# Focused queries, keys and values in fp16 products of two parts each, and three moves at the borders of the expert steps

## The chip, the cores and the metric

The kernel runs on one core of one Trainium2 chip. TensorE (PE) multiplies matrices and turns tiles by a product with the identity; VectorE (DVE), ScalarE (ACT) and GpSimd (POOL) do the elementwise work; SyncE (SP) issues most transfers. Each engine works through its own list of instructions in order, and semaphores make one wait for another. The metric is the time of one execution in microseconds (us) on the device.

## What is computed

Two decoder layers over one sequence of 2048 rows of 256 numbers, each with a self-attention, a cross-attention to 1601 rows of context and a feed-forward part. The change lies where layer 0 ends (a mixture of experts, two of eight for each row) and layer 1 begins (a linear attention with focused queries and keys). Cut to that:

```python
# end of layer 0: top 2 of 8 experts
logits = x @ gate_w.T
topk_vals, topk_idx = top_k(logits, 2)
weights = one_hot-spread softmax(topk_vals)
x = x + sum over e of weights[:, e] * (layernorm(x) @ weight[e])
# layer 1, attention: 16 heads of 16
qkv = layernorm(x) @ w_qkv.T
q = norm_last(relu(q) + 1e-6); k = norm_last(relu(k) + 1e-6)
q = norm_last(q ** 3); k = norm_last(k ** 3)
kv = einsum('bhnd,bhne->bhde', k, v)
z = 1 / (einsum('bhnd,bhd->bhn', q, k.sum(axis=2)) + 1e-6)
out = einsum('bhnd,bhde,bhn->bhne', q, kv, z)
```

## The kernel before

The 2048 rows are 16 tiles of 128 rows; `x` (in the trace `x_res`) holds them all in on-chip memory. The program is a row of blocks, one for each stage, with a barrier of all engines between two blocks. The function of interest is `projection_experts_queries`: it does the output projection of layer 0's cross-attention, the experts, and layer 1's queries, keys and values. Its neighbour behind it is `linear_attention`.

Inside the block each engine has a loop over steps n = 0 to 21. In step n three tiles are under way: tile n + 6 is projected (until n = 9), tile n goes through the experts (until n = 15), and tile f = n - 6 is focused, that is, normalised and multiplied into queries, keys and values (from n = 6). A step's order is written out by hand on every engine:

- PE: the first quarter of the experts, the turn of projected and focused rows (`turn_pair`), the second quarter, the queries and keys of tile f (`queries`), the turn of the next expert rows, the third quarter, the projection, the logits, the last quarter, the values (`values`), and the key-value product of an earlier tile (`outer`). An expert quarter is six fp16 passes of 512 columns, since rows and expert weights are already split in two fp16 parts. From n = 15 on the turn of the next focused tile (f + 1) stands behind the queries of tile f.
- ScalarE: the turned rows are copied out of the accumulator memory into `pxo` (`copy_pair`), the expert results with weights (`pscaled`, in `weigh`), the split of expert rows (`prepare`), squares (`squared`), the normalised focused rows `pxf` (`focused_rows`), the exponent of the gate (`exponent`), and the values into a ring (`value`).
- VectorE: the sums of expert results into `x_res` (`accumulate`), statistics, the ReLU of queries and keys into `pfa` (`relu`), cubes and their sums (`third`), and a string of small instructions that forms the gate's mixture `pmix` (`mixture`).
- GpSimd: the rest of the expert sums (`gather`, `add`), the query cubes into `q_rows` (`query_cubes`), the key shares `pk` (`key_shares`), and two additions of bias rows (`biased`, `plus`; the second until f = 12).

Queries, keys and values are fp32 products of `pxo` (turned fp32 rows) with `w_qkv`. Queries are made turned, two halves of 128 columns; keys and values are 256 columns each. An fp32 product appears as two records in the trace.

Some waits that matter: PE's second expert quarter of step n + 1 waits for ScalarE's `weigh(n, 3)`, which stands behind `exponent(n + 1)` on ScalarE, and that waits for VectorE's `mixture(n + 1)`. PE's third quarter waits for VectorE's `accumulate(n, 0)`. In step 15 ScalarE loads the square-root table ahead of tile 10's focused rows. At the start of `linear_attention` PE runs three products of no use (`idle_products`) and VectorE builds a block-diagonal matrix `lbd`, which the first real products (L2228) need.

## Time and profile before

| | us |
|---|---|
| runs shown: median (lowest to highest) | 1656.85 (1654.17 to 1657.5) |
| the profiled execution, its own time | 1654.85 |
| span of the profiled execution, first to last instruction | 1653.1 |
| PE busy, share of the span | 1588.1, 96% |
| VectorE busy | 1480.7, 90% |
| ScalarE busy | 1317.2, 80% |
| GpSimd busy | 421.0, 25% |

The shares are means over stages that have different limits. Busy PE is not PE at its peak: records of matmuls overlap, so a pass's cost is read from the distance of starts. The self- and cross-attention of layer 0 fill the span to about 1250 us; the block of projection, experts and queries follows, to 1428 us; then come the linear attention, layer 1's cross-attention and its feed-forward part. Rows in brackets at the end of a line are idle time ahead of an instruction and what ended it.

### The profile page before, as it was taken

How to read it: one execution, taken by the hardware profiler on the slowest of the kernel's cores; microseconds unless marked ns; L12 is line 12 of the kernel's file. 1: busy time of each engine (PE TensorE's matmuls, PEld its weight loads, DVE VectorE, ACT ScalarE, POOL GpSimd, SP SyncE). 2: the span in 40 equal slices, each digit the busy share in tenths (PEclk: the TensorE clock that was granted, in tenths of full speed). 3: DMA queues.
4: the chain of work that ended last, by engine and by line, in shares of the span. 5: the costliest groups of instructions: out<-in, count | busy, mean ns of one | idle time of the engine just before them, and what ended most of it. 6: DMA issues, size and time to landing. Idle time of an engine off the chain costs nothing. (4 is left out here: it accounts for less than half of the span.)

```text
span 1653.1 us, 36744 instructions
## 1 busy us (share of the span) xinstructions
PE 1588.1 (96%) x14562; PEld 645.4 (39%) x14562; DVE 1480.7 (90%) x2156; ACT 1317.2 (80%) x2566; POOL 421.0 (25%) x675
## 2 busy tenths in 40 slices
PE   7999999999999999999999999999998999989997
PEld 4542222232223232223322222222224676867873
DVE  7899999989999999988999999999975787688876
ACT  5519999879988989898899999999995565555544
POOL 6800100212222412301310111111003455553302
PEclk9999999999999999999999999999999999999999
DMA  5000010001110211110220101101002000024561
GB/s 150 14 13 14 15 14 14 14 14 21 33 14 14 44 22 14 27 21 14 82 61 14 27 14 20 21 14 27 8 8 90 1 2 1 1 38 94 99 104 52
DMA packets 148027, 52.35 MB, mean 32 GB/s; under 512 B 137424, under 2 KB 146128, under 8 KB 147600
## 3 DMA queue, kind: packets, MB, share of 16 engines
q1 hardware_dynamic: 147152, 48.62, 14.6%
q8 instruction: 116, 1.90, 0.5%
q10 hardware_dynamic: 704, 1.38, 0.2%
q14 instruction: 55, 0.45, 0.1%
HBM read 14.07 MB, written 2.10 MB: 10 GB/s over the span
## 5 line engine op out<-in xcount | busy, mean ns | idle before, releaser
L968 DVE TENSOR_REDUCE mxp<-ps_m 128x2 f32<-128x1024 f32 (+2 forms) x928 | 1049.0, 1195 | 41.4 <-PE ps_m L747 40.0
L897 ACT ACTIVATE work<-ps_s 128x512 f32<-128x512 f32 x1856 | 1001.9, 597 | 76.0 <-PE ps_s L771 49.1
L797 PE MATMUL ps_av<-work,vst 128*32 128x256 f32 x7424 | 592.8, 391 | 14.7 <-ACT avs L904 12.3
L771 PE MATMUL ps_s<-qb,k_stack 50*128 50x512 f16 x1856 | 565.6, 382 | 0.5 <-ACT v_rows L915 0.3
L747 PE MATMUL ps_m<-k_stack,qa 48*128 48x512 f16 (+1 forms) x2048 | 534.3, 358 | 2.2 <-PEq L1123 0.5
L797 PEld LDWEIGHTS ps_av<-work,vst 128*32 128x32 f32 x7424 | 147.0, 108 | 383.1 <-ACT work L897 321.2
L771 PEld LDWEIGHTS ps_s<-qb,k_stack 50*128 50x128 f16 x1856 | 119.6, 94 | 378.6 <-ACT work L897 321.7
L747 PEld LDWEIGHTS ps_m<-k_stack,qa 48*128 48x128 f16 x2048 | 108.2, 93 | 21.3 <-DVE mxp L968 14.6
L616 POOL TENSOR_SCALAR mtmp<-negm 128x16 f32<-128x16 f32 x32 | 8.2, 256 | 390.3 <-DVE negm L973 390.2
L602 POOL COPY vst<-v_rows 128x1024 f32<-128x1024 f32 (+1 forms) x32 | 30.6, 957 | 141.5 <-PE ps_av L797 141.4
L682 POOL TENSOR_TENSOR q_rows<-avs,rc 128x256 f32<-128x256 f32 x31 | 19.2, 619 | 173.2 <-DVE rc L979 173.2
L1652 PE MATMUL pbank<-k_stack,pxh 128*128 128x512 f16 x128 | 48.5, 379 | 2.5 <-DVE x_res L2020 1.6
L2584 PE MATMUL ops_o<-k_stack,opht 128*128 128x192 f16 (+1 forms) x195 | 48.0, 246 | 1.7 <-DVE x_res L2767 1.7
L2752 DVE TENSOR_TENSOR opl<-opn,oph 128x1024 f16<-128x1024 f32 (+1 forms) x32 | 32.3, 1045 | 19.1 <-ACT oph L2671 16.1
L1653 PE MATMUL pbank<-k_stack,pxh 128*128 128x512 f16 x128 | 48.5, 379 | 0.0
L1106 POOL CAST qnat<-q_rows 128x256 f16<-128x256 f32 x60 | 22.2, 399 | 102.0 <-issue 52.2
L2586 PE MATMUL ops_o<-k_stack,oplt 128*128 128x192 f16 (+1 forms) x195 | 47.9, 246 | 0.0
L2585 PE MATMUL ops_o<-rows_l,opht 128*128 128x192 f16 (+1 forms) x195 | 47.9, 246 | 0.0
L2656 ACT ACTIVATE oqh<-ops_x,near 128x128 f16<-128x128 f32 x30 | 9.4, 364 | 42.2 <-PE ops_x L2551 42.2
L1857 ACT ACTIVATE pscaled<-pbank,pmix 128x256 f32<-128x256 f32 x64 | 26.7, 469 | 16.3 <-PE pbank L1656 13.8
L1656 PE MATMUL pbank<-k_stack,pxl 128*128 128x512 f16 x128 | 38.1, 379 | 0.1
L2664 ACT ACTIVATE opn<-ops_s,onm 128x1024 f32<-128x1024 f32 (+1 forms) x32 | 29.4, 925 | 10.1 <-DVE onm L2746 9.8
(449 smaller groups left out, 1998.0 us busy)
## 6 DMA issues: line engine op xcount, KB each, us to landing
x_res<-in_x SPq DMA_DIRECT2D x4, 512.0 KB, 9.3
w_experts<-in_w_experts SPq DMA_DIRECT2D x1, 2048.0 KB, 8.1
out<-x_res SPq DMA_DIRECT2D x8, 256.0 KB, 2.1
v_rows<-in_ctx_c SPq DMA_DIRECT2D x1, 1664.0 KB, 7.6
work<-in_ctx_t SPq DMA_DIRECT2D x1, 1456.0 KB, 13.7
...
```

Source lines behind the costliest of these rows:

```text
L747: m = pe.matmul(ps_m[:, b, e, col:col + width], qa[n % 3][e * HALF:e * HALF + MAXROWS, a, j, :], STACKS[g][e * HALF:e * HALF + MAXROWS, gr ...
L771: pe.matmul(ps_s[:, bank, :], STACKS[part(n)][rows, group(n) * PAIRS + j, t * P:t * P + P], qb[n % 2][rows, :, j, :], start=True, stop=Tru ...
L797: m = pe.matmul(ps_av[32 * h:32 * h + 32, cols], vst[n % 2][:, t, h, :], pbuf[(tau[n] + t) % 2][:, h, cols], start=(t == 0 and half == 0), ...
L897: a.activation(pbuf[g % 2][:, h, :], ps_s[:, b, :], ACT.Exp, scale=factor).then_inc(s["exp"], 1)
L968: v.tensor_reduce(dst, src, AX.X, ALU.max).then_inc(s["mred"], 1)
L1652: pe.matmul(bank[i % 2][:, :], xh[n % 2][:, k, :], weh[:, k, cols], start=(k == 0), stop=False)
L1653: pe.matmul(bank[i % 2][:, :], xh[n % 2][:, k, :], wel[:, k, cols], start=False, stop=False)
L1656: m = pe.matmul(bank[i % 2][:, :], xl[n % 2][:, k, :], weh[:, k, cols], start=False, stop=(k == 1))
L2584: pe.matmul(att(n), pht[n % 2][0:r, t, :], vh[0:r, t, :], start=(t == 0), stop=False)
L2585: pe.matmul(att(n), pht[n % 2][0:r, t, :], vl[0:r, t, :], start=False, stop=False)
L2586: m = pe.matmul(att(n), plt[n % 2][0:r, t, :], vh[0:r, t, :], start=False, stop=(t == TM - 1))
L2752: v.tensor_tensor(pl[:, PIECES[k]], pn[n % 2][:, PIECES[k]], ph[:, PIECES[k]], ALU.subtract).then_inc(s["pl"], 1)
```

## The change

The focused rows and the weights `w_qkv` are each split into two fp16 parts, high and low, and a product becomes three: high by high, high by low, low by high.

The rows: ScalarE makes the normalised rows `pxf` in fp32 as before, then casts them into the high part of `pxs` (two buffers of two parts); GpSimd subtracts that from `pxf` and gives the low part (`low_rows`). PE turns both parts in fp16 (four turns in place of two) into the same accumulator memory, read as fp16, and ScalarE copies them into `pxq`. In the steps that also project a tile, `copy_pair` is now two copies.

The weights: VectorE finds the largest absolute weight (step 1), PE spreads it over the partitions (steps 2 and 3), VectorE forms a power of two as scale, ScalarE writes the scaled high part `pwqh` (step 4) and VectorE the low part `pwql` (step 5). The epsilon of the ReLU is scaled with it (`keps`), and the values are scaled back as ScalarE copies them.

The three moves: ScalarE's load of the square-root table goes behind tile 9's squares; PE runs two idle products in its last step of the block; and in `linear_attention` GpSimd's additions of bias wait until VectorE has built its first matrices.

```diff
+        wqh, wql = (sb(f"pwq{k}", [P, 2, 3 * D], F16) for k in "hl")
+        xs, xq = [sb(f"pxs{p}", [P, 2, D], F16) for p in range(2)], [sb(f"pxq{p}", [P, 4, P], F16) for p in range(2)]
...
+        def halves(c):
+            return lane(c)[:, 2:4, :].bitcast(F16).rearrange("p a (b n) -> p (a b) n", b=2)
...
+            def low_rows(f):
+                g.wait_ge(s["xh"], f + 1)
+                g.tensor_tensor(xs[f % 2][:, 1, :], xf[f % 2][:, :], xs[f % 2][:, 0, :], ALU.subtract).then_inc(s["xs"], 1)
...
+                if n >= T - 1 and focused(n + 1) is not None:
+                    low_rows(focused(n + 1))
                 if f == T - 1:
                     key_shares(f)
                     query_cubes(f)
                 elif f is not None:
                     query_cubes(f)
                     key_shares(f)
+                if n < T - 1 and focused(n + 1) is not None:
+                    low_rows(focused(n + 1))
                 if n < T:
                     add(n)
...
             def queries(f, c):
                 if f == 0:
-                    pe.wait_ge(loads[0], 16 * len(loads[1]))
+                    pe.wait_ge(s["whigh"], 1)
+                    pe.wait_ge(s["wlow"], 2)
...
+            def three_products(out, c, cols):
                 for k in range(2):
-                    m = pe.matmul(query_bank(c)[:, D:2 * D], xo[c % 2][:, 2 + k, :], w[:, k, D:2 * D], start=(k == 0), stop=(k == 1))
-                m.then_inc(s["qk"], 1)
+                    pe.matmul(out, xq[c % 2][:, k, :], wqh[:, k, cols], start=(k == 0), stop=False)
+                    pe.matmul(out, xq[c % 2][:, k, :], wql[:, k, cols], start=False, stop=False)
+                    m = pe.matmul(out, xq[c % 2][:, 2 + k, :], wqh[:, k, cols], start=False, stop=(k == 1))
+                return m
...
-                        m = pe.matmul(out[:, j * P:j * P + P], w[:, k, j * P:j * P + P], xo[c % 2][:, 2 + k, :],
-                                      start=(k == 0), stop=(k == 1))
+                        pe.matmul(part_of, wqh[:, k, cols], xq[c % 2][:, k, :], start=(k == 0), stop=False)
+                        pe.matmul(part_of, wqh[:, k, cols], xq[c % 2][:, 2 + k, :], start=False, stop=False)
+                        m = pe.matmul(part_of, wql[:, k, cols], xq[c % 2][:, k, :], start=False, stop=(k == 1))
...
                     if f is not None:
-                        pe.wait_ge(s["xf"], f + 1)
-                    turn_pair(c, None if t is None else qf[:, t, :], None if f is None else xf[f % 2])
+                        pe.wait_ge(s["xs"], f + 1)
+                    turn_pair(c, None if t is None else qf[:, t, :], None if f is None else xs[f % 2])
...
+                if n == T + LAG:
+                    idle_products(pe, turn_wf[:, 0:2, :].rearrange("p a b -> p (a b)"), ident[:, :], w[:, 0, 0:D], 2)
...
-                e.copy(xo[c % 2][:, lo:hi, :], lane(c)[:, lo:hi, :]).then_inc(s["copied_wf"], 1)
+                if lo == 0:
+                    m = e.copy(xo[c % 2][:, 0:2 if c >= PAIRS else 4, :], lane(c)[:, 0:2 if c >= PAIRS else 4, :])
+                if hi == 4 and c >= PAIRS:
+                    m = e.copy(xq[c % 2][:, :, :], halves(c))
+                m.then_inc(s["copied_wf"], 1)
...
                 e.activation(xf[f % 2][:, :], x[:, f, :], ACT.Identity, bias=fnmr[:, f:f + 1], scale=frstd[:, f:f + 1]).then_inc(s["xf"], 1)
+                e.wait_ge(s["xf"], f + 1)
+                e.copy(xs[f % 2][:, 0, :], xf[f % 2][:, :]).then_inc(s["xh"], 1)
...
-                if n == T - 1:
-                    e.activation(warm[:, :], gain[:, :], ACT.Sqrt)
...
+                if n == 4:
+                    e.wait_ge(s["wpow"], POWER)
+                    e.activation(wqh[:, :, :], w[:, :, :], ACT.Copy, scale=kscale[:, 0:1]).then_inc(s["whigh"], 1)
                 if n + 1 < T:
                     exponent(n + 1)
+                if n == T - 1:
+                    e.activation(warm[:, :], gain[:, :], ACT.Sqrt)
...
+            def weight_powers(n):
+                if n == 1:
+                    v.wait_ge(loads[0], 16 * len(loads[1]))
+                    w_power(v.tensor_reduce(kpeak[:, :], w[:, :, :], AX.XY, ALU.max, apply_absolute_value=True))
+                if n == 2:
+                    v.wait_ge(s["wmade"], 1)
+                    w_power(v.tensor_reduce(ktop[:, :], ps_top, AX.X, ALU.max))
+                    w_power.wait()
+                    w_power(v.tensor_scalar(kdiag[:, :], ident[0:1, 0:1], ktop[:, :], None, ALU.mult))
+                if n == 3:
+                    v.wait_ge(s["wmade"], 2)
+                    w_power(v.tensor_copy(kbound[:, :], ps_all))
+                    w_power.wait()
+                    power_scale(v, w_power, kbound[:, :], kfloor[:, :], kscale[:, :], kback[:, :])
+                    assert w_power.n == POWER, w_power.n
+                    v.tensor_scalar(keps[:, :], kscale[:, :], EPS_FOCUS, None, ALU.mult).then_inc(s["wlow"], 1)
+                if n == 5:
+                    v.wait_ge(s["whigh"], 1)
+                    v.scalar_tensor_tensor(wql[:, :, :], w[:, :, :], kscale[:, 0:1], wqh[:, :, :], ALU.mult, ALU.subtract).then_inc(s["wlow"], 1)
...
                     whole(accumulate(n, 2))
                     if f is None:
                         residual(t, 2)
+                    if n == 5:
+                        weight_powers(n)
                     if n + 1 < T:
                         whole(mixture(n + 1))
+                    if n < 5:
+                        weight_powers(n)
...
             g.memset(ot[:, :, 0:S + 2:S + 1], 0.0).then_inc(s["pad"], 1)
+            g.wait_ge(s["tap1"], 1)
             for n in range(HELD, T):
                 g.tensor_tensor(x[:, n, :], x[:, n, :], bias[:, :], ALU.add).then_inc(s["bias"], 1)
```

In the rows of the order a name ahead of `<-` is what is written, the names behind it what is read. GpSimd in steps 16 and 17 before, from the cubes of tile 10 to the key shares of tile 11 (`pk`), with the addition of bias to `x_res` between them:

```order
L1576 TENSOR_TENSOR q_rows<-psquare0,pfa0 128x256
L1568 TENSOR_TENSOR pk2<-pcube0,prs0 128x256
L1580 TENSOR_TENSOR x_res<-x_res,b1_proj 128x256
L1576 TENSOR_TENSOR q_rows<-psquare1,pfa1 128x256
L1568 TENSOR_TENSOR pk3<-pcube1,prs1 128x256
```

The same stretch now:

```order
L1590 TENSOR_TENSOR pxs1<-pxf1,pxs1 128x256
L1586 TENSOR_TENSOR q_rows<-psquare0,pfa0 128x256
L1578 TENSOR_TENSOR pk2<-pcube0,prs0 128x256
L1594 TENSOR_TENSOR x_res<-x_res,b1_proj 128x256
L1590 TENSOR_TENSOR pxs0<-pxf0,pxs0 128x256
L1586 TENSOR_TENSOR q_rows<-psquare1,pfa1 128x256
L1578 TENSOR_TENSOR pk3<-pcube1,prs1 128x256
```

The low part of tile 11 (`pxs1`) stands ahead of tile 10's cubes, and that of tile 12 behind tile 10's addition.

ScalarE in the same two steps before, from tile 11's rows to tile 11's squares:

```order
L1836 ACTIVATE pxf1<-x_res,pfnmr,pfrstd 128x256
...
L1817 COPY pxo0<-pturn_wf 128x256
L1867 ACTIVATE psquare0<-pfa0 128x512
L1879 COPY pv2<-pbank2 128x2x128
L1836 ACTIVATE pxf0<-x_res,pfnmr,pfrstd 128x256
L1817 COPY pxo1<-pturn_e 128x256
L1867 ACTIVATE psquare1<-pfa1 128x512
```

and now:

```order
L1888 ACTIVATE pxf1<-x_res,pfnmr,pfrstd 128x256
L1890 CAST pxs1<-pxf1 128x256
...
L1868 COPY pxq0<-pturn_wf 128x512
L1921 ACTIVATE psquare0<-pfa0 128x512
L1933 ACTIVATE pv2<-pbank2,pkback 128x2x128
L1888 ACTIVATE pxf0<-x_res,pfnmr,pfrstd 128x256
L1890 CAST pxs0<-pxf0 128x256
L1868 COPY pxq1<-pturn_e 128x512
L1921 ACTIVATE psquare1<-pfa1 128x512
```

The cast of a tile's rows stands behind them; the squares of tile f stand behind the copy of tile f + 1, as they did.

VectorE where step 1 passes into step 2, before: the last instructions of tile 2's mixture (`pmix0`), then tile 2's first expert sum into `x_res`:

```order
L2000 TENSOR_SCALAR pwa<-iota8,ppair,pw1 128x8
L2003 TENSOR_SCALAR pwb<-iota8,ppair,pw2 128x8
L2008 TENSOR_TENSOR pmix0<-pwa,pwb 128x8
L2016 SCALAR_TENSOR_TENSOR x_res<-pbank0,pmix0,x_res 128x256
L2020 SCALAR_TENSOR_TENSOR x_res<-pbank0,pmix0,x_res 128x256
```

and now:

```order
L2058 TENSOR_SCALAR pwa<-iota8,ppair,pw1 128x8
L2061 TENSOR_SCALAR pwb<-iota8,ppair,pw2 128x8
L2066 TENSOR_TENSOR pmix0<-pwa,pwb 128x8
L2118 TENSOR_REDUCE pkpeak<-w1_qkv 128x1
L2074 SCALAR_TENSOR_TENSOR x_res<-pbank0,pmix0,x_res 128x256
L2078 SCALAR_TENSOR_TENSOR x_res<-pbank0,pmix0,x_res 128x256
```

The maximum over the weights stands between the mixture and the sum.

## Rows read from the trace of the kernel before

**Rows 1.** Windows: start:end, length; busy PE, PEld, DVE, ACT, POOL (instructions); clock.

```profile
1309.50:1350.20 40.70, 39.89 (x225) 27.87 (x226) 33.69 (x115) 25.09 (x59) 22.80 (x32) 1.00 0.00 1
1350.20:1395.40 45.20, 45.20 (x262) 31.13 (x261) 37.49 (x131) 28.13 (x67) 26.28 (x36) 1.00 0.01 1
1428.70:1433.00 4.30, 4.22 (x17) 3.69 (x18) 1.56 (x7) 0.00 (x0) 2.14 (x4) 0.60 0.02 4
```

**Rows 2.** Timeline (start, busy us, instruction, [idle before, releaser]): VectorE's ReLU, tiles 2, 5, 7.

```profile
1333.61 0.69 DVE L2037 TENSOR_SCALAR pfa<-pbank 128x512 f32<-128x512 f32 x1 [0.45 <-PE pbank L1673]
...
1362.68 0.69 DVE L2037 TENSOR_SCALAR pfa<-pbank 128x512 f32<-128x512 f32 x1 [0.20 <-PE pbank L1673]
...
1380.77 0.69 DVE L2037 TENSOR_SCALAR pfa<-pbank 128x512 f32<-128x512 f32 x1 [0.63 <-PE pbank L1673]
```

**Rows 3.** Timeline of PE in step 14: queries, keys, next instruction.

```profile
1387.85 1.05 PE L1679 MATMUL pbank<-pxo,w_qkv 128*128 128x128 f32 x8
1388.74 1.03 PE L1673 MATMUL pbank<-w_qkv,pxo 128*128 128x256 f32 x4
1389.61 0.38 PE L1631 MATMUL pturn_e<-ident,pxe 128*128 128x128 f32 x2
```

**Rows 4.** Timeline of PE in the first stage: eight fp16 turns, next instruction.

```profile
36.13 0.61 PE L1183 MATMUL hkps<-identh,hknat 128*128 128x128 f16 x8
36.58 0.39 PE L1161 MATMUL hturn<-ident,hxn 128*128 128x128 f32 x2
```

**Rows 5.** Timeline, steps 2 to 11; last, a group: busy us, mean ns, idle before.

```profile
1278.44 0.39 PE L1652 MATMUL pbank<-k_stack,pxh 128*128 128x512 f16 x1 [0.24 <-DVE x_res L2020]
...
1292.02 0.17 DVE L2008 TENSOR_TENSOR pmix<-pwa,pwb 128x8 f32<-128x8 f32 x1
1292.60 0.48 DVE L2016 SCALAR_TENSOR_TENSOR x_res<-pbank,pmix,x_res 128x256 f32<-128x256 f32 x1 [0.41 <-PE pbank L1656]
...
1299.92 0.20 ACT L1849 ACTIVATE pex<-pdif 128x1 f32<-128x1 f32 x1 [1.62 <-DVE pdif L1987]
...
1309.95 0.39 PE L1652 MATMUL pbank<-k_stack,pxh 128*128 128x512 f16 x1 [0.49 <-ACT pscaled L1857]
...
1360.42 0.69 DVE L2063 TENSOR_REDUCE ppeak<-fold 128x1 f32<-128x512 f32 x1
...
L2796 DVE SCALAR_TENSOR_TENSOR rows_l<-ctx_n,ctx_gain,k_stack 128x1344 f16<-128x1344 f32 x1 | 1.6, 1609 | 0.0
```

**Rows 6.** Timeline of step 15: ScalarE's table load, PE's turn of tile 10.

```profile
1398.04 1.28 ACT L1907 ACT_TABLE_LOAD   x1
...
1400.08 0.44 PE L1615 MATMUL pturn_e<-ident,pxf 128*128 128x128 f32 x2 [1.26 <-ACT pxf L1836]
```

**Rows 7.** Timeline of the tail: addition, turn, copy, squares, cubes, shares; last turn and cubes.

```profile
1405.93 0.73 POOL L1580 TENSOR_TENSOR x_res<-x_res,b_proj 128x256 f32<-128x256 f32 x1
...
1406.01 0.38 PE L1615 MATMUL pturn_wf<-ident,pxf 128*128 128x128 f32 x2
...
1406.43 0.37 ACT L1817 COPY pxo<-pturn_wf 128x256 f32<-128x256 f32 x1 [1.00 <-PE pturn_wf L1615]
1406.93 0.63 ACT L1867 ACTIVATE psquare<-pfa 128x512 f32<-128x512 f32 x1
...
1407.64 0.96 POOL L1576 TENSOR_TENSOR q_rows<-psquare,pfa 128x256 f32<-128x256 f32 x1 [0.98 <-ACT psquare L1867]
1408.84 0.62 POOL L1568 TENSOR_TENSOR pk<-pcube,prs 128x256 f32<-128x256 f32 x1 [0.24 <-DVE prs L2053]
...
1420.30 0.38 PE L1615 MATMUL pturn_wf<-ident,pxf 128*128 128x128 f32 x2
...
1426.62 0.73 POOL L1576 TENSOR_TENSOR q_rows<-psquare,pfa 128x256 f32<-128x256 f32 x1
```

**Rows 8.** Timeline of PE at the start of the linear attention.

```profile
1428.78 2.80 PE L113 MATMUL lpsn<-w_proj,ident 128*128 128x256 f32 x6 [1.50 <-PEq L89]
1431.38 2.48 PE L2228 MATMUL lpsn<-lbd,q_rows 128*128 128x136 f32 x16
```

56 lines of the change are left out of this document (41 added, 15 removed).

## The prediction

> **What bounds the kernel now.** I read the windows by stage first, then the engines of the one stage that the change touches, in order of time. The attention stages, three quarters of the span, keep every instruction; only the stage of projection, experts and queries (1250 to 1428 us) and the first 5 us behind it change. That stage has three parts with different limits.
>
> In steps 0 to 5 there are no focused tiles yet. PE works almost without a pause there, but twice it waits for the other engines: in step 2 for VectorE's sum (0.24 us of idle) and in step 6 for ScalarE's scaled rows (0.49 us), which wait for VectorE's mixture [rows 5]. VectorE's string of instructions ends last at these two places.
>
> In steps 6 to 14 PE is busy for 39.89 of 40.70 and 45.20 of 45.20 us [rows 1]. VectorE is close behind. It waits for PE's products ahead of each ReLU, and that idle time is what VectorE can give up: 0.45 us for tile 2, none for tiles 3 and 4 (no such wait is shown), 0.20 for tile 5, and for the five others 0.63 (tile 7, shown) or more [rows 2].
>
> From step 16 on only focused tiles are left, one in about 3.6 us: the turns of tiles 11 and 15 start at 1406.01 and 1420.30, four steps apart [rows 7]. PE issues nearly without a gap there too; ScalarE, VectorE and GpSimd follow it.
>
> **The change part by part: TensorE.** For one tile the fp32 queries take 0.89 us (1387.85 to 1388.74) and the fp32 keys 0.87 (to 1389.61) [rows 3]; the values are the same shape as the keys, 0.87. In fp16 with three products there are twelve passes of 128 columns and two times six of 256. Eight fp16 passes of 128 columns, each with its own weight load, went from 36.13 to 36.58, 0.056 each [rows 4]; a pass of 256 is then about 0.11 (estimate: double). So 12 x 0.056 = 0.67, and 6 x 0.11 = 0.66 twice: 1.99 in place of 2.63. Four fp16 turns in place of two fp32 turns are even: 4 x 0.056 = 0.22, and two fp32 passes of 128 columns are 0.22 as well (eight in 0.89). PE gets **0.65 us a step**.
>
> The Trainium skill (TensorE: Matmul & The Clock Gate, section Back-to-back issue gap) speaks against this: in a stream of weight loads and matmuls of 128 columns it has each settle at about 81 ns. By that figure the twelve passes would be 0.97 us and the step's gain 0.35, and the sum below would come out 1 us later; this case's rows have 56 ns, weight loads included [rows 4], so the sum goes by these.
>
> **What of that arrives.** From the queries of tile 0 to those of tile 9 there are nine intervals. VectorE's work per tile does not shrink, so an interval shrinks by no more than VectorE's idle time: 0.45, 0, 0 and 0.20 for tiles 2 to 5. For the five others the cap is PE's 0.65, less where the queries now wait for ScalarE's second copy (0.1 to 0.3 us later than today, the copy row in [rows 7] being 0.37 for 256 columns); I take 0.55 each, 2.75. Together 3.4. GpSimd's extra subtraction and the pointer in the ReLU lengthen VectorE's small instructions somewhat; I take 0.3 off: **-3.1**. Bounds: -1.65 (0.2 in each of the five) and -5.85 (nine times 0.65, VectorE no limit).
>
> **The weights' parts (steps 1 to 5).** Four groups of instructions go into VectorE's string. The absolute maximum over 128x1536 comes right ahead of step 2's sum, for which PE already waits: a 128x512 maximum holds VectorE from 1360.42 to the next start about 0.6 later, and a two-input instruction of 128x1344 takes 1.61 [rows 5], so 1536 columns are 1.7 to 1.85, all of it on the path: **+1.8**. The two tiny instructions after step 2 lie in a wait for PE; the seven after step 3 (one column each; by the 0.17 of the mixture's last instruction about 1.2 us) lie partly in the 0.41 that VectorE waits there [rows 5], the rest under PE's own work of step 4; I cost them at nothing, 0.8 if that cover fails. ScalarE's 128x1536 conversion (1.67, an estimate from 0.37 for 256 and 0.63 for 512 columns in [rows 7]) lies in its wait of 1.62 for step 5's exponent [rows 5]; without that cover it would cost its whole length. The low part (two inputs, 1536 columns, 1.61 x 1536/1344 = 1.84) stands ahead of step 6's mixture; ScalarE's exponent, its scaled rows and PE's second expert block wait for it in turn, and PE is idle there already: **+1.8**. The first queries then wait for two copies in place of one, +0.3, and PE's two tiny products add 0.15. Sum **+4.05**, bounds 1.7 (one of the two long ones hidden) and 4.9.
>
> **The last expert step (15).** ScalarE's table load of 1.28 no longer stands ahead of tile 10's rows, for which PE sits idle 1.26 [rows 6]. In its place come the cast (0.4 to 0.6, between the copy's 0.37 and the squares' 0.63 in [rows 7]) and GpSimd's subtraction (0.73, as its addition of the same shape [rows 7]): even. **0**, bounds -0.4 and +0.4.
>
> **The tail (steps 16 to 21).** Here the change makes a ring that was not there. GpSimd takes its work in order, and in step n it now has: low part of tile f+1, cubes of f, key shares of f, addition of the bias. PE's turn of f+1 waits for the low part; ScalarE's copy waits for the turn; the squares of f stand behind that copy on ScalarE; the cubes wait for the squares; and the next low part stands behind cubes, shares and addition. Its length, from [rows 7]: low part 0.73 (as the addition), to PE 0.05, turn to copy 0.42 (1406.01 to 1406.43), copy to squares 0.50, squares to cubes 0.71 (to 1407.64), cubes to shares 1.20 (to 1408.84), shares 0.62, addition 0.73, which is 4.96, less some overlap of ends: **4.9 us**, 4.2 where tile 13 has no addition. Today nothing in this ring leads back to PE's turn. From turn 11 to turn 15 that is 3 x 4.9 + 4.2 = 18.9 in place of 14.29: +4.6. The first lap starts late too: tile 11's low part stands behind the addition that ends at 1406.66, so turn 11 comes near 1407.45 and not at 1406.01: +1.4. Behind turn 15 the engines are less crowded: from 1420.30 to the end of the last cubes (1427.35) it is 7.05 now; the same steps with fp16 products make 6.4: -0.65. Sum **+5.4**. Bounds: +3.0 if the low part takes 0.4 and the addition overlaps, +8 if the clock (below) falls in PE's pauses.
>
> **The border of the stages.** The granted clock is 0.60 in the first 4.3 us of the next stage [rows 1], a mean of its two levels of 1.2 and 2.4 GHz, and the first PE instruction there follows 1.50 us of idle time [rows 8]. PE's six idle-product records fill 1428.78 to 1431.38, 0.43 each [rows 8], double the 0.22 of the same shape at full clock (0.87 for four in [rows 3]). Two products more ahead of the border lie in PE's wait for the last shares and cost nothing. If they keep the clock, 1.3 us go there, and about 0.4 in the products behind; GpSimd's additions moved behind VectorE's first instructions then take away what would be late next. If not, nothing is gained. I take half, **-0.85**, bounds 0 and -1.7.
>
> **The sum.** +4.05 - 3.1 + 0 + 5.4 - 0.85 = **+5.5 us** on the profiled execution's own 1654.85 (span 1653.1). That execution is 2.0 under the median of the three runs, 1656.85; from the middle of the two, 1655.85, the changed kernel comes to **1661**.
>
> **Rivals.** *The tail keeps its pace:* the low parts run ahead, because GpSimd finds room for them ahead of PE's turn, and steps stay at 3.6. For it: GpSimd is busy 26.28 of 45.20 us in steps 10 to 14 [rows 1], so it has room; against it: the order of its queue. Then +4.05 - 3.1 + 0.8 - 0.85 = +0.9: **1656.5**, no change. *PE bounds everything:* VectorE yields, both in steps 7 to 11 and in the tail, and the change is faster. It gains 5.85 to step 15 and 0.65 in five tail steps, 3.25, and the full 1.7: 4.05 - 5.85 - 3.25 - 1.7 = -6.75, **1649**. It decides from the point at which a tile's low part is done before PE has ended the queries ahead of it, each step. Against it: no idle time at tiles 3 and 4 [rows 2]. *The clock falls in the tail:* in a 4.9 us lap PE has some 2.7 us of work and 2.2 of pause, more than anywhere in this stage today; at half clock each lap would be longer by the turn and what follows, 0.5 a lap, and the last products too, about +3: **1664**.
>
> **How the numbers follow.** Chances: forecast 0.60, tail at its old pace 0.20, PE bounds everything 0.10, clock falls 0.10. The smallest difference that a measurement of this kernel can tell from none is about 0.2%, 3.3 us. The forecast's own range is +2 to +9 (1658 to 1665), and an eighth of it lies under 3.3. Slower: 0.60 x 0.87 + 0.10 = 0.62. Same: 0.60 x 0.13 + 0.20 x 0.8 = 0.24. Faster: 0.10 + 0.20 x 0.2 = 0.14. The range for 8 in 10 takes in the second rival and its spread and leaves out the third: 1654 to 1666.5.
>
> **What would show it.** In the changed profile: (1) PE's second expert block of step 2 starts 1.8 later after VectorE's maximum, and step 6's queries about 4 later. (2) Three products of a tile take 2.0 us in all; PE is idle in steps 8 to 11. (3) In the tail PE's turns stand 4.9 apart, released by GpSimd, and GpSimd is idle only while it waits for squares. (4) The clock in the first 4 us of the next stage is 1.0, or it is not. The prediction is wrong if the turns of tiles 11 to 15 stay under 4 us apart, or if PE's waits in steps 2 and 6 do not grow.

## The result

The changed kernel takes 1663.20 us in the median of six runs (1660.69 to 1666.91), the kernel before 1656.28 (1653.07 to 1657.50, six runs): a ratio of 1.0044, 95% interval 1.0034 to 1.0054. It is slower by 6.9 us; forecast were 1661 and slower. The profiled execution of the changed kernel took 1665.07 (span 1663.3), 1.9 over its median; that of before was 1.4 under its own.

To compare the traces I lined them up at VectorE's first expert sum of tile 0, which starts at 1262.18 before and at 1261.70 after: all ahead of it is the same work, and the 0.48 comes from far ahead of the change. The table gives the delay, that is, how much later than before an instruction starts once the traces are so aligned; the second profile of the changed kernel is the first experiment below.

| place | forecast | profile after | second profile |
|---|---|---|---|
| first product of tile 0's queries (1311.78 before) | +4.05 | +4.16 | +4.17 |
| ReLU of tile 9 (1398.85) | +0.95 | +5.12 | +2.35 |
| turn of tile 10 (1400.08) | +0.95 | +5.21 | +2.44 |
| turn of tile 11 (1406.01) | +2.35 | +6.71 | +3.95 |
| turn of tile 15 (1420.30) | +6.95 | +11.15 | +8.47 |
| VectorE's first instruction of the next stage (1428.79) | +6.3 | +10.53 | +7.84 |
| VectorE's first reciprocal there (1432.96) | +5.5 | +8.85 | +6.17 |
| end of the span (1653.1) | +5.5 | +10.68 | +7.92 |

The first profile has one thing that no sum of mine held, a fall of TensorE's granted clock in step 6; the second does not have it.

### The profile page after: what moved, and what is told of

It is laid out like the page before. It is cut to its first block and busy times, and to the rows that moved or that the text cites. A ratio compares the mean times of both kernels' runs of the same rounds, so it can differ in the third digit from the quotient of the medians.

```text
span 1663.3 us, 37130 instructions
## 1 busy us (share of the span) xinstructions
PE 1586.0 (95%) x14729; PEld 637.0 (38%) x14729; DVE 1490.5 (90%) x2167; ACT 1329.3 (80%) x2587; POOL 429.9 (26%) x691
```

## The profile of the changed kernel

**Setup** (steps 1 to 6, in which the weights are split). Timeline of VectorE and PE in steps 2 and 6 (start, busy us, instruction, idle time ahead of it and what ended it), against [rows 5]:

```profile
1276.82 1.75 DVE L2118 TENSOR_REDUCE pkpeak<-w_qkv 128x1 f32<-128x1536 f32 x1
...
1278.63 0.27 PE L1739 MATMUL ps_kv<-ident,pkpeak 128*1 128x128 f32 x1 [0.92 <-DVE pkpeak L2118]
1279.54 0.39 PE L1679 MATMUL pbank<-k_stack,pxh 128*128 128x512 f16 x1 [0.64 <-DVE x_res L2078]
...
1309.77 1.80 DVE L2133 SCALAR_TENSOR_TENSOR pwql<-w_qkv,pkscale,pwqh 128x1536 f16<-128x1536 f32 x1
...
1313.19 0.39 PE L1679 MATMUL pbank<-k_stack,pxh 128*128 128x512 f16 x1 [2.21 <-ACT pscaled L1911]
...
1315.46 0.26 PE L1713 MATMUL pbank<-pxq,pwqh 128*128 128x128 f16 x1 [0.79 <-ACT pxq L1868]
```

The two long instructions, the maximum over the weights and their low part, are 1.75 and 1.80. PE's idle time in step 2 goes from 0.24 to 0.92 + 0.64, and ahead of the second expert block of step 6 from 0.49 to 2.21, with 0.79 more ahead of the first queries.

**Products.** Timeline of PE in step 7: first product of the queries, first of the keys, next turn, against [rows 3]:

```profile
1327.46 0.23 PE L1713 MATMUL pbank<-pxq,pwqh 128*128 128x128 f16 x1
...
1328.15 0.27 PE L1704 MATMUL pbank<-pwqh,pxq 128*128 128x256 f16 x1
...
1328.80 0.38 PE L1658 MATMUL pturn_e<-ident,pxe 128*128 128x128 f32 x2
```

Queries 0.69, keys 0.65, and the values are as long as the keys: 1.99 a tile, as worked out ahead. A pass of the queries took 57 ns (0.69 by 12), its weight load included, where the Trainium skill (TensorE: Matmul & The Clock Gate, section Back-to-back issue gap) has 81; this trace does not agree with that figure.

**Tail.** Timeline of step 15 (the turn of tile 10) and of one lap of GpSimd, PE and ScalarE in steps 16 and 17, against [rows 6, 7]:

```profile
1404.81 0.40 PE L1642 MATMUL pturn_e<-identh,pxs 128*128 128x128 f16 x4 [1.36 <-POOL pxs L1590]
...
1411.51 0.67 POOL L1590 TENSOR_TENSOR pxs<-pxf,pxs 128x256 f16<-128x256 f32 x1
1412.24 0.40 PE L1642 MATMUL pturn_wf<-identh,pxs 128*128 128x128 f16 x4 [2.02 <-POOL pxs L1590]
1412.67 0.59 ACT L1868 COPY pxq<-pturn_wf 128x512 f16<-128x512 f16 x1 [2.34 <-PE pturn_wf L1642]
1413.15 0.63 ACT L1921 ACTIVATE psquare<-pfa 128x512 f32<-128x512 f32 x1
1413.86 0.97 POOL L1586 TENSOR_TENSOR q_rows<-psquare,pfa 128x256 f32<-128x256 f32 x1 [1.68 <-ACT psquare L1921]
1415.07 0.62 POOL L1578 TENSOR_TENSOR pk<-pcube,prs 128x256 f32<-128x256 f32 x1 [0.24 <-DVE prs L2111]
1415.64 0.72 POOL L1594 TENSOR_TENSOR x_res<-x_res,b_proj 128x256 f32<-128x256 f32 x1
1416.33 0.67 POOL L1590 TENSOR_TENSOR pxs<-pxf,pxs 128x256 f16<-128x256 f32 x1
1417.05 0.40 PE L1642 MATMUL pturn_e<-identh,pxs 128*128 128x128 f16 x4 [0.48 <-POOL pxs L1590]
```

This is the ring as forecast. Read it as a circle: low part (POOL), turn (PE, released by POOL), copy and squares (ACT, released by PE), cubes, shares and addition (POOL, released by ACT), next low part. From low part to low part it is 4.82, from turn to turn 4.81.

**Clock and border.** Windows of step 6, of the tail and of the first 4.3 us of the linear attention (busy time and instructions of PE, PEld, DVE, ACT, POOL, then the granted clock), against the last line of [rows 1]:

```profile
1314.00:1322.00 8.00, 7.21 (x34) 4.64 (x32) 3.84 (x9) 4.01 (x10) 4.03 (x6) 0.57 0.00 0
1412.00:1418.00 6.00, 5.29 (x44) 4.35 (x45) 3.38 (x10) 2.89 (x7) 3.07 (x5) 0.72 0.00 0
1438.70:1443.00 4.30, 3.92 (x27) 3.55 (x28) 2.59 (x10) 0.00 (x0) 2.20 (x4) 1.00 0.01 4
```

Timeline of PE at the border, against [rows 8]:

```profile
1438.83 1.53 PE L113 MATMUL lpsn<-w_proj,ident 128*128 128x256 f32 x6 [1.58 <-PEq L89]
1440.20 2.02 PE L2312 MATMUL lpsn<-lbd,q_rows 128*128 128x136 f32 x16
```

At the border the clock is 1.00 where it was 0.60, and the six idle records last 1.37 in place of 2.60. In step 6 it is 0.57 over 8 us, most of them at the lower level of 1.2 GHz. It falls between 1314.4 and 1314.6 (0.89 there, 0.50 in the next 0.2 us): behind the wait of 2.21 us and 1.4 us of work, and just ahead of the wait of 0.79, which begins at 1314.67. So only the first of the two waits stands ahead of the fall, and not 3.0 us, as the expectation of the first experiment has it.

## The experiments

All were timed against the kernel before on the same chip; the ratios have 95% intervals. The places are those of the table above, aligned in the same way, from one profile each: the delay of TensorE's first queries, of tile 9's ReLU, of VectorE's first instruction behind the block (its end) and of its first reciprocal there; last the time from that reciprocal to the end of the span. Not all runs had the same chip, so between rows the ratios say more than the medians. No edit of the changed kernel has an interval clear of e1_again's, only e4_moves_alone has; so what an edit does is read from its aligned places, and the times can only agree with that or not.

| run | median us | ratio | first queries | ReLU 9 | end of block | reciprocal | reciprocal to end, us |
|---|---|---|---|---|---|---|---|
| before | 1656.05 to 1656.91 | 1 | 0 | 0 | 0 | 0 | 220.1 |
| e1_again | 1662.46 | 1.0035 (1.0022 to 1.0049) | +4.17 | +2.35 | +7.84 | +6.17 | 221.9 |
| e2_ring | 1660.31 | 1.0020 (1.0011 to 1.0029) | +4.18 | +2.35 | +5.16 | +4.80 | 220.7 |
| e3_wql_behind | 1661.52 | 1.0032 (1.0021 to 1.0042) | +3.47 | +1.66 | +7.46 | +5.42 | 220.7 |
| e4_moves_alone | 1654.21 | 0.9983 (0.9974 to 0.9992) | -0.02 | -0.02 | -1.50 | -3.18 | 223.4 |
| e5_no_idle | 1664.36 | 1.0051 (1.0038 to 1.0065) | +4.16 | +2.36 | +7.78 | +8.36 | 221.0 |
| e7_ahead | 1660.40 | 1.0031 (1.0019 to 1.0043) | +4.17 | +2.37 | +5.09 | +3.42 | 221.1 |
| e8_both | 1663.28 | 1.0043 (1.0029 to 1.0057) | +2.43 | +2.02 | +4.39 | +2.72 | 224.7 |
| e9_fourth | 1665.22 | 1.0056 (1.0042 to 1.0070) | +4.17 | +5.58 | +10.57 | +8.90 | 220.3 |
| e10_low_pool | 1662.49 | 1.0034 (1.0021 to 1.0048) | +2.54 | +1.64 | +7.44 | +5.76 | 220.7 |
| e11_short_peak | 1662.37 | 1.0034 (1.0022 to 1.0047) | +2.61 | +1.50 | +6.92 | +5.25 | 220.3 |
| e12_all | 1660.75 | 1.0028 (1.0016 to 1.0041) | +2.54 | +1.65 | +4.39 | +2.72 | 221.4 |
| e13_apart | 1662.19 | 1.0037 (1.0023 to 1.0051) | +4.14 | +0.80 | +6.29 | +6.10 | 220.7 |

### The changed kernel again

> The changed kernel once more, nothing edited. Its first profile shows TensorE at half its clock in step 6 for some 6.6 us, behind 3.0 us of waiting, and this was in no sum of mine; six runs lay between 1660.7 and 1666.9 with mean clocks of 0.993 to 0.999. Theory: the fall in step 6 comes in some executions and not in others, costs about 3 us where it comes, and makes the spread; then a second profile without it is near 1660, one with it near 1664, and everything else (the setup +4, laps of 4.8 us in the tail, the border at full clock) is the same in both. Rival: the fall is in every execution, and the spread is something else; then the second profile has it too, whatever its time.

Measured: no fall in step 6, though PE waits as long there. The window of step 6, then the wait in PE's timeline:

```profile
1314.00:1322.00 8.00, 7.21 (x52) 4.86 (x51) 6.04 (x18) 4.22 (x12) 5.00 (x8) 1.00 0.01 2
```

```profile
1313.37 0.39 PE L1679 MATMUL pbank<-k_stack,pxh 128*128 128x512 f16 x1 [2.22 <-ACT pscaled L1911]
```

Up to the first queries the two profiles are the same (+4.16 and +4.17); tile 1's ReLU is 2.77 earlier than in the first profile (+3.22 against +5.99), and that is the price of the fall. Of the eight profiles in which PE waits 2.2 us here, two have a fall in step 6: the first one, and e11_short_peak, with 4 us at 0.57 from 0.3 us behind that wait on. Of the four in which it waits 0.5 to 0.6, none has. So some executions pay it, and the first profile, at 1665.07, was one of these.

### The ring: GpSimd's order, then ScalarE's too

```diff
                     query_cubes(f)
+                    if n >= T and focused(n + 2) is not None:
+                        low_rows(f + 2)
                     key_shares(f)
...
+                if n == T - 1:
+                    low_rows(f + 2)
                 if f is not None and f < HELD:
                     plus(f)
```

> GpSimd's queue in the tail in another order: the low part of tile f + 2 stands right behind the cubes of tile f, ahead of the key shares and the addition of bias. Theory (the ring through GpSimd's order sets the tail): shares 0.62, addition 0.72 and their wait leave the ring, a lap goes from 4.81 to 3.5 or 3.6 us (then ScalarE's chain of copy, squares, value, rows and cast is next), turn 11 comes 0.7 earlier, and the time falls by 4.5 to 5.5 to 1658.0. Rival (the lap is set by the sum of work, or by TensorE's clock, not by the order): laps stay at 4.6 or more, the time within 1 us of 1663.

Measured: turns of tiles 10 to 15 at 1403.42, 1410.17, 1413.81, 1418.36, 1422.66 and 1426.97. Turn 11 is 0.7 earlier; from 11 to 15 it is 16.80 and not 18.73; 2.2 us of time less, half of what I expected. So GpSimd's order closes the ring, but behind it there is a second one. ScalarE and GpSimd in step 17:

```profile
1414.72 0.63 ACT L1925 ACTIVATE psquare<-pfa 128x512 f32<-128x512 f32 x1
...
1415.71 0.93 ACT L1998 ACTIVATE k_stack<-ctx_n,ctx_gain 128x768 f16<-128x768 f32 x1
1416.53 0.59 ACT L1892 ACTIVATE pxf<-x_res,pfnmr,pfrstd 128x256 f32<-128x256 f32 x1
1417.15 0.41 ACT L1894 CAST pxs<-pxf 128x256 f16<-128x256 f32 x1
...
1417.63 0.67 POOL L1590 TENSOR_TENSOR pxs<-pxf,pxs 128x256 f16<-128x256 f32 x1 [1.24 <-ACT pxs L1894]
```

GpSimd waits for ScalarE's cast, and that stands behind squares, values and a conversion of context rows of 0.93, which I had left out. So both orders were changed:

```diff
                     copy_pair(c + 1, 2, 4)
+                if n >= T and focused(n + 2) is not None:
+                    focused_rows(f + 2)
                 if f is not None:
                     squared(f)
...
+                if n >= T and focused(n + 2) is not None:
+                    low_rows(f + 2)
                 if f == T - 1:
                     key_shares(f)
                     query_cubes(f)
```

> Rows, cast and low part of tile f + 2 are made a tile ahead: ScalarE makes them ahead of the squares of tile f, GpSimd subtracts ahead of the cubes of tile f. Theory (two rings, one through GpSimd's order and, as the run with GpSimd's order alone showed with 4.3 to 4.55, a second through ScalarE's order with its conversion of context rows of 0.7): with both cut, the lap is the largest sum of work, ScalarE's, 0.48 + 0.63 + 0.45 + 0.53 + 0.36 + 0.67 = 3.1; turns of tiles 11 to 15 take 13 us in all in place of 18.8, turn 11 comes 0.7 earlier; time 1656.0. Rival (GpSimd's work with its latencies, or the clock, sets a lap of 4.2 or more): 1660 or more.

Measured: turns 11 to 15 take 14.20 (1408.72 to 1422.92), against 18.73 in the changed kernel and 14.29 before. But the end of the block comes 2.75 earlier than in e1_again and not 6.5, and the time is 1660.4 and not 1656. Most of what is left of the delay comes in the first lap: tile 10's ReLU stands at +1.78 and its query cubes at +4.31, because on ScalarE the squares of tile 10 stand behind tile 11's copy, which waits for GpSimd's low part, and behind tile 12's rows and cast. From there to the end of the block it is 0.8 more. What sets the pace of these laps is seen in steps 17 and 18:

```profile
1414.54 0.63 ACT L1925 ACTIVATE psquare<-pfa 128x512 f32<-128x512 f32 x1 [1.10 <-DVE pfa L2101]
...
1415.20 0.43 DVE L2112 TENSOR_TENSOR pcube<-psquare,pfa 128x256 f32<-128x256 f32 x1 [0.70 <-ACT psquare L1925]
...
1417.83 0.38 PE L1771 MATMUL plogit<-pdiag,ones 3*128 3x3 f32 x2 [1.32 <-DVE pdiag L2157]
```

ScalarE's squares wait for VectorE's ReLU and VectorE's cubes wait for the squares, tile by tile, with VectorE's small strings between, for the last of which PE waits 1.32. GpSimd's query cubes are 3.83 apart in the mean (1411.39 to 1426.72 in four laps); before it was 3.77 (1407.64 to 1422.70). The same pair of engines is found in the tail of the kernel before, for tiles 11, 12 and 14, whose ReLU waits for nothing. Ahead of tile 13's ReLU VectorE waited for TensorE there:

```profile
1417.21 0.69 DVE L2037 TENSOR_SCALAR pfa<-pbank 128x512 f32<-128x512 f32 x1 [0.73 <-PE pbank L1673]
```

So in most laps this pair, and not TensorE, set the tail's pace before the change, and with TensorE's shorter products e7_ahead is no faster there. That those products could not have shortened the tail in any order is not shown: PE was idle for only 0.30 of the 14.29 us, and no run shortens its products there alone.

### The low part of the weights

```diff
-                    if n == 5:
-                        weight_powers(n)
                     if n + 1 < T:
                         whole(mixture(n + 1))
-                    if n < 5:
+                    if n <= 5:
                         weight_powers(n)
```

> VectorE's low part of the weights (1.80 us) stands behind the mixture of step 6 and not ahead of it. Theory: TensorE's wait for the scaled rows in step 6 goes from 2.21 us back to about 0.5; the queries of tile 0 then wait a little for the low part (0.3 to 0.6); the first queries come 1.3 to 1.7 earlier, and since TensorE no longer waits 3 us there, its clock does not fall in step 6. Time 1661.5 if the clock counts for nothing, 1659.5 if it does in most executions. Rival: the delay only moves (the first expert sum of step 6 and with it the third expert block come 1.8 later), and the time stays within 0.7 of 1663.2.

Measured: PE waits 0.49 for the scaled rows, but then

```profile
1315.26 0.22 PE L1713 MATMUL pbank<-pxq,pwqh 128*128 128x128 f16 x1 [1.82 <-DVE pwql L2133]
```

The wait has moved; the first queries come only 0.70 earlier, and that stays to tile 9. Neither answer was right; that the time, 1661.52, is one that the theory named is luck, since the 1.3 to 1.7 behind it did not come. In the next run the low part is cut in three pieces (queries and keys behind the mixture, values ahead of the first ReLU), together with e7_ahead's edit:

```diff
-                    v.scalar_tensor_tensor(wql[:, :, :], w[:, :, :], kscale[:, 0:1], wqh[:, :, :], ALU.mult, ALU.subtract).then_inc(s["wlow"], 1)
+                    weight_low(0)
+                    weight_low(1)
...
+                    if n == LAG:
+                        weight_low(2)
                     if f is not None:
                         relu(f)
```

> The same, and the low part of the weights in three pieces, queries' and keys' behind the mixture of step 6, values' ahead of the first ReLU, where VectorE waits. Theory: TensorE waits for 0.5 in step 6 for the scaled rows and for 0.6 for the queries' piece, in place of 2.2 and 0.8; 1.5 less than the run with the rows ahead alone: 1654.5. Rival (VectorE is late anyway in steps 7 to 9, so what step 6 gains is lost again): no less than that run.

Measured: the rival. The first queries come 1.74 earlier than in e7_ahead, the first ReLU 0.32, and so it stays. VectorE around that ReLU:

```profile
1316.15 0.73 DVE L2148 SCALAR_TENSOR_TENSOR pwql<-w_qkv,pkscale,pwqh 128x512 f16<-128x512 f32 x1
1316.80 0.74 DVE L2105 TENSOR_SCALAR pfa<-pbank,pkeps 128x512 f32<-128x512 f32 x1
```

There is no idle time ahead of it: VectorE is late, and its 1.8 us of work count wherever they stand in its order. The time is 2.9 over e7_ahead's, although the block ends 0.70 earlier; in the profile that is lost behind the border (below). Then GpSimd made the pieces:

```diff
+            def weight_low(i):
+                part_of = slice(i * D, i * D + D)
...
+                g.tensor_scalar(w[:, :, part_of], w[:, :, part_of], kscale[:, 0:1], None, ALU.mult).then_inc(s["wscaled"], 1)
+                g.wait_ge(s["wscaled"], i + 1)
+                g.tensor_tensor(wql[:, :, part_of], w[:, :, part_of], wqh[:, :, part_of], ALU.subtract).then_inc(s["wlow"], 1)
```

> GpSimd makes the low part of the weights, in three pieces in its idle time of steps 4 and 5 (it scales the weights in place and subtracts the high part); VectorE's 1.80 us are gone. Theory (from the run with the pieces on VectorE, where the queries of tile 0 came 1.7 earlier and its ReLU only 0.3: the 1.8 us count because they are VectorE's work, wherever in its order they stand): now the first ReLU too comes 1.5 to 1.8 earlier than in the changed kernel, and the distance is kept to tile 9; time 1660.8. Rival (something else holds the first ReLU, TensorE or GpSimd's later sums): the first ReLU gains less than 0.6, time 1662.

Measured: first queries 1.63 earlier, first ReLU 1.33, but tile 9's only 0.71. On GpSimd a piece of 512 columns takes far longer than on VectorE (1.56 and 1.16 against 0.73):

```profile
1316.11 1.56 POOL L1600 TENSOR_SCALAR w_qkv<-w_qkv,pkscale 128x512 f32<-128x512 f32 x1
1317.75 1.16 POOL L1602 TENSOR_TENSOR pwql<-w_qkv,pwqh 128x512 f16<-128x512 f32 x1
```

GpSimd's own additions come later for it, and at 1321.73 PE waits 0.37 for VectorE. VectorE is held up too: an instruction of one column with two inputs in step 6's mixture (`pw`) starts at 1312.62, 0.02 behind a subtraction of GpSimd, takes 1.14 us where it took 0.16 in e1_again, and ends with that subtraction. Half of the gain lasts; the time doesn't show it.

### The maximum over the weights

```diff
-                    w_power(v.tensor_reduce(kpeak[:, :], w[:, :, :], AX.XY, ALU.max, apply_absolute_value=True))
+                    w_power(v.tensor_reduce(kpeak[:, :], w[:, 0, 0:32], AX.X, ALU.max, apply_absolute_value=True))
```

> The maximum over the weights reads 32 columns in place of 1536 (it leaves out the rest, so the scale may be off by a power of two); all else is the changed kernel. Theory: the 1.75 us ahead of step 2's sum go to 0.2, TensorE's waits in step 2 from 0.92 and 0.64 to about 0.25 in all, and everything behind it comes 1.3 earlier: first queries +2.8 and not +4.2 against the kernel before, time 1661.2. Rival (TensorE's waits in steps 3 to 5 take it back, since VectorE has idle time there in which it catches up in any case): the first queries gain less than 0.5.

Measured: step 2's sum and everything to the first queries come 1.56 to 1.57 earlier. So the maximum's price is 1.57 and it lies on the path. At the ReLU 0.86 are left; this profile has the fall in step 6.

### A fourth product

```diff
-                    m = pe.matmul(out, xq[c % 2][:, 2 + k, :], wqh[:, k, cols], start=False, stop=(k == 1))
+                    pe.matmul(out, xq[c % 2][:, 2 + k, :], wqh[:, k, cols], start=False, stop=False)
+                    m = pe.matmul(out, xq[c % 2][:, 2 + k, :], wql[:, k, cols], start=False, stop=(k == 1))
```

> A fourth product, low part by low part, is added to queries, keys and values: TensorE's work per tile grows by a third of 2.0 us, 0.66. Theory (VectorE bounds steps 7 to 9, the ring the tail, and TensorE only some of steps 10 to 14): nothing in steps 7 to 9 and in the tail, 0.3 to 0.5 in the steps 10 to 14 that are shorter than before, 0.66 at the first tile; time 1664.3. Rival (TensorE bounds everything): 16 tiles by 0.66, 1673.

Measured: 1665.22, 2.8 over e1_again's (3.6 when each is taken against the kernel before on its own chip), where VectorE's bound gave 1.8 and TensorE's 10.6. Tile 9's ReLU is 3.23 later. By tiles, against e1_again: 0.44 at the first ReLU, 0.47 at the second, then 0.29 in all up to tile 4, then 0.32, 0.56, 0.09, 0.49 and 0.57; in the tail 0.5 of it is got back. So 0.66 more on TensorE cost nothing in the tail and little at tiles 2 to 4 and at tile 7; at tiles 0 and 1 they cost two thirds of their length, and half to nearly all of it at tiles 5, 6, 8 and 9. TensorE bounds some of these steps, and neither bound holds for all.

### VectorE and GpSimd at the same time

The interval from tile 4's to tile 5's ReLU is 0.76 longer in e1_again than before, where I had expected a gain. VectorE's instructions are the same, but two of them are longer: the logits' difference and, for tile 4, the key cubes. The group of the logits' difference (line, form, count | busy us, mean ns), 1310 to 1400, before; then in e1_again (its tenth, of 0.14, stood ahead of 1310 before); then, in the timeline of e1_again, GpSimd's addition and that difference in step 11:

```profile
L1987 DVE TENSOR_TENSOR pdif<-pm 128x1 f32<-128x1 f32 x9 | 2.0, 225 | 0.0
```

```profile
L2045 DVE TENSOR_TENSOR pdif<-pm 128x1 f32<-128x1 f32 x10 | 4.0, 404 | 0.0
```

```profile
1369.98 0.73 POOL L1568 TENSOR_TENSOR x_res<-x_res,pscaled 128x256 f32<-128x256 f32 x1
1370.12 0.60 DVE L2045 TENSOR_TENSOR pdif<-pm 128x1 f32<-128x1 f32 x1
```

One column takes 0.60 and ends at 1370.72; GpSimd's addition ends at 1370.71. In the other steps from 10 to 14 it is the same, within 0.02. In the kernel before nine of the ten take 0.22 or 0.23 and end within 0.02 of the addition too, which had then begun 0.5 earlier; the new subtraction pushed the addition into this instruction. The key cubes of tile 4 and GpSimd's query cubes, before and in e1_again, show the same from both sides:

```profile
1355.56 0.42 DVE L2048 TENSOR_TENSOR pcube<-psquare,pfa 128x256 f32<-128x256 f32 x1
1355.60 0.96 POOL L1576 TENSOR_TENSOR q_rows<-psquare,pfa 128x256 f32<-128x256 f32 x1 [1.96 <-ACT psquare L1867]
```

```profile
1358.31 0.73 POOL L1586 TENSOR_TENSOR q_rows<-psquare,pfa 128x256 f32<-128x256 f32 x1 [2.28 <-ACT psquare L1921]
1358.33 0.98 DVE L2106 TENSOR_TENSOR pcube<-psquare,pfa 128x256 f32<-128x256 f32 x1
```

The engine that starts first keeps its length (0.42 or 0.73), and the other one's instruction is longer. To test it, GpSimd's addition was held back until the logits' difference is written:

```diff
+                if LAG <= n < T - 1:
+                    g.wait_ge(s["dif"], n + 2)
                 if n < T:
                     add(n)
```

> GpSimd's first addition of expert results waits, in steps 6 to 14, until VectorE has written the difference of the two best logits of the next tile. In the changed kernel's second profile that difference (one column) takes 0.59 or 0.60 us in steps 10 to 14 and ends each time within 0.02 us of the end of GpSimd's addition, which has been pushed into it by the new subtraction; before the change it took 0.225 in the mean. Theory (the two engines exclude each other in such instructions, so the new subtraction costs VectorE far more than the 0.3 us that I allowed): the difference takes 0.23 or less in all steps; the intervals that VectorE bounds (tile 4 to 5, tile 6 to 7) shrink by 0.36 each, the others by nothing; ReLU of tile 9 is 0.7 earlier, time 1661.8. Rival (the 0.6 is the instruction's own wait for its input, not GpSimd): it stays at 0.6 and the intervals stay.

Measured, the same group:

```profile
L2047 DVE TENSOR_TENSOR pdif<-pm 128x1 f32<-128x1 f32 x10 | 1.4, 140 | 0.0
```

All ten take 0.14, and tile 9's ReLU comes 1.55 earlier than in e1_again, twice what I expected; the edit also takes away the 0.09 by which the instruction had been too long in nine steps before the change. That GpSimd's addition holds VectorE's instruction up is shown. The time is the same within its interval: in this profile the clock falls at the border in spite of the idle products.

### The border and the moves alone

```diff
-                if n == T + LAG:
-                    idle_products(pe, turn_wf[:, 0:2, :].rearrange("p a b -> p (a b)"), ident[:, :], w[:, 0, 0:D], 2)
```

> The changed kernel without the two idle products at the end of the block; the wait of GpSimd for VectorE's first matrices and the table load stay. Theory (the two products keep the clock over the border): the clock is back at about 0.6 in the first 4 us of the linear attention, and the time rises by 1.7 over the changed kernel's 1662.5, to 1664.2. Rival (the fp16 products, or GpSimd's later additions, keep it): the clock stays at 1.0 there and the time at 1662.5.

Measured: 1664.36, as the theory has it. The border's window, then PE's timeline there:

```profile
1436.70:1441.00 4.30, 4.27 (x13) 3.76 (x14) 0.99 (x6) 0.00 (x0) 2.18 (x4) 0.50 0.01 4
```

```profile
1436.73 2.90 PE L113 MATMUL lpsn<-w_proj,ident 128*128 128x256 f32 x6 [1.58 <-PEq L89]
```

The border costs 2.25 more than in e1_again (+0.58 in place of -1.67). The moves in the kernel before:

```diff
-                if n == T - 1:
-                    e.activation(warm[:, :], gain[:, :], ACT.Sqrt)
...
                     exponent(n + 1)
+                if n == T - 1:
+                    e.activation(warm[:, :], gain[:, :], ACT.Sqrt)
...
+                if n == T + LAG:
+                    idle_products(pe, turn_wf[:, 0:2, :].rearrange("p a b -> p (a b)"), ident[:, :], w[:, 0, 0:D], 2)
...
+            g.wait_ge(s["tap1"], 1)
             for n in range(HELD, T):
```

> The kernel before with the three moves at the borders alone, in fp32. Theory of the border: with two idle products more at the end of the block the clock is 1.0 in the first 4 us of the next stage, where it was 0.60, and 1.7 us go; the table load behind the squares takes up to 1 us of TensorE's 1.26 of idle time in step 15, but delays what follows it on ScalarE by as much, so 0 to -0.8. Time 1654.2, ratio 0.9985. Rival: the clock at the border falls anyhow, or later, and the time is that of before within 0.5.

Measured: 1654.21, 0.9983 (0.9974 to 0.9992), less than either kernel. That it is to the tenth what the theory gave is luck: the border came as said, but the table load's move is worth 1.50 where 0 to 0.8 were expected. The turn of tile 10 in PE's timeline, then the border's window:

```profile
1399.61 0.38 PE L1615 MATMUL pturn_e<-ident,pxf 128*128 128x128 f32 x2
```

```profile
1428.20:1432.50 4.30, 3.98 (x27) 3.66 (x28) 2.57 (x10) 0.00 (x0) 2.19 (x4) 1.00 0.01 4
```

PE no longer waits 1.26 for tile 10's rows [rows 6], and nothing later on ScalarE gives that back: -1.50 from tile 10 on. The clock at the border gives 1.68 more. Against this version, the products in parts cost 8.3 us.

### All together

```diff
+                if n >= T and focused(n + 2) is not None:
+                    low_rows(f + 2)
...
+                if n == 4:
+                    weight_low(0)
```

> Rows a tile ahead in the tail, and the low part of the weights on GpSimd. Theory (the two terms are apart in time and add up): the border comes 2.7 (tail) and 1.7 (setup) earlier than in the changed kernel, time 1658.5. Rival (what the stages behind the border do with TensorE's clock decides: from the border to the end the profiles so far spread from 220.1 to 224.7): the border comes as early as said, and the time is still 1661 or more.

Measured: the block ends 3.45 earlier than in e1_again, where 4.4 were expected (GpSimd's half gain); the time is 1660.75, only 1.7 less. The rival has half of it. What is behind the border is the same code in all, and yet the time from the border's reciprocal to the end goes from 220.1 to 224.7. The windows of the last 60 us show the granted clock there, before and in e8_both:

```profile
1593.10:1653.10 60.00, 44.39 (x310) 28.23 (x307) 38.41 (x96) 27.85 (x53) 11.99 (x8) 0.97 0.28 69
```

```profile
1600.00:1660.00 60.00, 41.59 (x270) 26.19 (x271) 39.63 (x88) 24.29 (x46) 10.40 (x8) 0.91 0.26 64
```

A mean of 0.97 is 3.6 us at half clock (60 x 0.03 x 2), 0.91 is 10.8. But the mean clock alone does not order the profiles: e1_again and e9_fourth both have 0.96, with 221.9 and 220.3. Lined up at the reciprocal, e8_both is as late as e1_again (0.56 and 0.58) until 200 us behind it and falls back by 4 us in the next 9. There VectorE's product `fyq`, which reads two inputs, takes 1.60 to 1.64 us in four laps running. The first of them with GpSimd's addition, in e8_both, and the same two in e1_again:

```profile
1637.29 1.15 POOL L3079 TENSOR_TENSOR ftotal<-fy,fmagic 128x512 f32<-128x512 f32 x1 [0.69 <-DVE fmagic L3045]
1637.37 1.62 DVE L3052 TENSOR_TENSOR fyq<-ftotal,fmagic 128x512 bf16<-128x512 f32 x1 [0.15 <-issue]
```

```profile
1640.63 0.69 DVE L3036 TENSOR_TENSOR fyq<-ftotal,fmagic 128x512 bf16<-128x512 f32 x1
1640.79 1.53 POOL L3063 TENSOR_TENSOR ftotal<-fy,fmagic 128x512 f32<-128x512 f32 x1 [0.69 <-DVE fmagic L3029]
```

In e1_again VectorE comes first and takes 0.69; in e8_both GpSimd is 0.08 ahead, VectorE takes 0.93 longer, and so it goes on for four laps, in which PE waits up to 2.57 for VectorE and its clock is low. So most of what e8_both lost is lost by the same collision of VectorE and GpSimd, and which engine comes first there is decided by a quarter of a microsecond (0.16 ahead or 0.08 behind). Why VectorE is late the first time (0.15 of idle time that no wait explains) stays open, and so does whether the other runs of e8_both lost their time in the same way.

## Why the prediction was right, step by step

**Weights' parts, +4.05: +4.17.** The maximum was put at 1.8 and cost 1.57. The low part was put at 1.8: the delay of VectorE's first expert sum grows by 1.72 from step 5's (+2.00) to step 6's (+3.72). The chain of small instructions was costed at nothing, and there the cover failed by half: the delay grows from +1.55 to +2.46 at step 4's sum, and 0.46 of this is got back by step 5. What follows to the first queries is 0.44, put at 0.45. So the near agreement is in part luck: the two long instructions cost 0.31 less than said, and the chain 0.45 more. (The lower bound of 1.7 does not follow from its terms; with one long instruction hidden 2.25 are left.) And that sum is for the first queries. What counts for later tiles is VectorE's work: e8_both took 1.74 off the first queries and 0.32 off the ReLU.

**What arrives, -3.1: -1.82** (from +4.17 to +2.35). This is the term that was mis-sized, and the step of it that failed is "I take 0.3 off" for GpSimd's subtraction and the pointer in the ReLU. In steps 6 to 14 the logits' difference grew from 225 to 404 ns (+1.9 us in nine), the key cubes from 425 to 488 (x9, +0.6, all of it at tile 4), the ReLU from 690 to 744 (x9, +0.5): 3.0 us more for VectorE where 0.3 were allowed. With the first of these undone (e13_apart), and the 0.09 a step that had been there before with it, the term is -3.34. TensorE's 0.64 a tile was right. By tiles, 0.51 came between the first queries and the first ReLU; four of the five tiles put at 0.55 gave 0.44 to 0.54 (1, 6, 8 and 9); the fifth, tile 7, lost 0.20; tile 5, put at a gain of 0.20, lost 0.76; and tiles 2 to 4 gave 0.25 together, where 0.45 were put, though not tile by tile as said (none at tile 2, 0.28 at tile 3).

**Step 15, 0: +0.09.** The two sides are even, as said, but each is larger: the table load's move is worth 1.50 by itself (e4_moves_alone) where 1.26 of idle time were counted, and cast and low part take it, which is 1.59 by the difference.

**Tail, +5.4: +5.40** (from +2.44 to +7.84). First lap +1.51 (forecast 1.4); turns 11 to 15 in 18.73 in the first profile and 18.81 in the second, laps of 4.81, 4.81, 4.81 and 4.30 in the first (forecast 18.9, of 4.9 and 4.2); behind turn 15 -0.63 (forecast -0.65). The mechanism is shown by e2_ring and e7_ahead, which cut the ring. What I had not seen is what stands behind it: a second ring through ScalarE's order, and then the pair of VectorE and ScalarE with laps as long as before.

**Border, -0.85: -1.67,** the end of the range that I halved. Of the 12 profiles with the idle products 10 have the full clock there; e2_ring and e13_apart do not and gain 0.36 and 0.19.

**The rest of the program, 0:** +1.8 in both profiles of the changed kernel, between +0.1 and +4.5 in others. 0.57 of the 1.8 arise about 21 us behind the reciprocal at full clock, where two instructions of VectorE with two inputs take 1.9 us together beside GpSimd's additions, and 1.34 before. The other 1.2 arise in the last stage, at the seventh `fyq`: VectorE waits 0.75 and 0.47 for PE, whose clock had been low, GpSimd's addition gets ahead, and `fyq` takes 1.03 and 1.31 in place of 0.69.

**The sum.** Up to the reciprocal it is +6.17 against +5.5 forecast, and the time is 6.9 (six runs) and 5.6 (five runs) over before. That it is so near is in part luck: 1.28 too little in what arrives and 0.82 too much at the border go against each other.

**The rivals.** The tail did not keep its pace, and TensorE does not bound everything (e9_fourth: 2.8 and not 10.6). The clock did fall in the tail, in both profiles (0.72 in 1412 to 1418 of the first), but the laps stayed at 4.81, so its 0.5 a lap did not come; that the first median, 1663.2, is nearer to this rival's 1664 than to 1661 does not speak for it. Where the clock did cost, in step 6, I had no rival. Of the signs that were named one came only in part: PE is idle for 1.54 of the 39.70 us from tile 1's ReLU to tile 5's in e1_again, and 1.26 of them lie in the last of these four intervals.
